# Expert stage: three maxima of each pair moved to later steps, small transfers ahead of loads, low part of turned y on GpSimd

## The diff under test

From the second iteration on the maxima run 14 steps ahead: the first iteration takes three more than its 32 (two in each of steps 22, 26 and 30), and each later iteration takes none in steps 13, 15 and 17 and two in steps 22, 26 and 30, the second of them at the end of the step. On SyncE's queue the second group's gather of outputs, the first inverses out and back, and the last shift rows are issued ahead of the loads of w_out, x2 and x2T. Turned y is copied by ScalarE a second time, in full precision, into a buffer that Q held earlier; ScalarE gives the bank free, and GpSimd subtracts the high part from the copy.

```diff
--- before.py
+++ after.py
@@ -790,11 +790,18 @@
 V_TAKEN = {9: (0,), 11: (1,), 13: (2,), 15: (3,)}
 FIRST_BEGIN = {11: (0,), 13: (1,), 15: (2,), 17: (3,)}
 FIRST_END = {12: (0,), 14: (1,), 16: (2,), 18: (3,)}
-TURN_Y_LOW = {15: (0,), 20: (1,)}
 HID_TAKEN = {17: (0,), 18: (1,), 19: (2,), 20: (3,), 23: (4,), 24: (5,), 25: (6,), 26: (7,)}
 SECOND_BEGIN = {23: (0,), 27: (1,), 29: (2,), 31: (3,)}
 SECOND_END = {24: (0,), 28: (1,), 30: (2,)}
 PV_STEP, AT_TURN = 1, 5
+MAX_SKIPPED, MAX_TWICE = (13, 15, 17), (22, 26, 30)
+
+
+def maxima_of_step(before, s):
+
+    counts = [(2 if k in MAX_TWICE else 0 if before and k in MAX_SKIPPED else 1) for k in range(STEPS)]
+    first = LEAD + (len(MAX_TWICE) if before else 0) + sum(counts[:s])
+    return range(first, first + counts[s])
 
 ORDER = ((QK, 0), (QK + 1, 1), (QK + 2, 0), (QK + 3, 1), (V, 0), (PROJ, 1), (V + 1, 0), (PROJ + 1, 1), (V + 2, 0),
          (PROJ + 2, 1), (V + 3, 0), (TURN_Y, 0), (PROJ + 3, 1), (HID, 0), (HID + 1, 1), (HID + 2, 0), (TURN_Y + 1, 1),
@@ -864,6 +871,7 @@
         acc = sb("acc", [P, T, D])
         y1 = sb("y1", [P, T, D])
         hid_full = sb("hid_full", [P, 2, S])
+        y1T = qk32[:, 0, :]
         b_hid = sb("b_hid", [P, M])
         stats, mv, rstd = sb("stats_b", [P, 6]), sb("mv_b", [P, 2, 2]), sb("rstd_b", [P, 2])
         var_eps = sb("var_eps_b", [P, 2])
@@ -890,6 +898,7 @@
         y1T_high, hid_high, hid_low = sem("y1T_high"), sem("hid_high"), sem("hid_low")
         acc_ready, stored = sem("acc_ready"), sem("stored")
         var_ready, rstd_ready = sem("var_ready"), sem("rstd_ready")
+        y1T_low = sem("y1T_low")
         dve_step = sem("dve_step")
 
         def in_order(pair_iteration):
@@ -1011,11 +1020,11 @@
                 load_v(first)
                 taken(-1, QK + 3)
                 load_qk(second)
+
+            def first_shift():
+                shift_rows(0, 0)
                 for g in (2, 3):
                     fill_stacks(g)
-
-            def first_shift():
-                shift_rows(0, 0)
                 taken(-1, V + 3)
                 load_v(expert_of(1, True))
 
@@ -1078,19 +1087,16 @@
                     if before >= 3:
                         sp.wait_ge(stored, (i - 1) // TOPK * DMA)
                     load_sums(i - 1)
+                gather_o(i, 1)
+                inverses_out(i, 0)
+                shift_rows(i, 3)
+                inverses_back(i, 0)
                 if left > 2 and even:
                     load_x2T(i + 2)
                 if before:
                     taken(i, PROJ + 3)
                 load_w_out(e_here)
                 load_x2(i)
-                gather_o(i, 1)
-                if before == 0:
-                    shift_rows(i, 3)
-                inverses_out(i, 0)
-                inverses_back(i, 0)
-                if before:
-                    shift_rows(i, 3)
                 if before and left > 2:
                     taken(i, HID + 5)
                     load_qk(e_ahead)
@@ -1239,7 +1245,7 @@
                 if n == 2:
                     pe.wait_ge(w_1_in[1], i * DMA)
                 if q == 0:
-                    pe.wait_ge(slot_taken[bank_of(TURN_Y + half)], slot_count(i, TURN_Y + half))
+                    pe.wait_ge(y1T_low, (i - 1) * (T // 2) + (half + 1))
                 bank, w_1 = slot(i, HID + n), w_a if q < 2 else w_b
                 for m in (2 * q, 2 * q + 1):
                     for c in range(C):
@@ -1286,8 +1292,9 @@
             def iteration(i, before, left):
                 for s in range(STEPS):
                     scores(i, s)
-                    if left > 1 or LEAD + s < STEPS:
-                        maxima(i, LEAD + s)
+                    ahead = [m for m in maxima_of_step(before, s) if left > 1 or m < STEPS]
+                    if ahead:
+                        maxima(i, ahead[0])
                     if before == 0 and s == 0:
                         gates.logits(1)
                     if before == 0 and s == PV_STEP + 2:
@@ -1311,6 +1318,8 @@
                             v_tile(i, t)
                     if before:
                         of_last_pair(i, s)
+                    for m in ahead[1:]:
+                        maxima(i, m)
 
             def main():
                 in_order(iteration)(pe)
@@ -1357,6 +1366,10 @@
                 bank = slot(i, TURN_Y + k)
                 act.copy(act_parts[:, 0, :, 2 * k * P:(2 * k + 2) * P],
                          bank[:].rearrange("p (c n) -> p c n", c=C)).then_inc(y1T_high, 1)
+                if due((i - 1) * (T // 2) + k):
+                    act.wait_ge(y1T_low, (i - 1) * (T // 2) + k)
+                act.wait_ge(qk_low, min((i + 2) * 4, PAIRS * 4))
+                act.copy(y1T[:], bank[:]).then_inc(slot_taken[bank_of(TURN_Y + k)], 1)
 
             def of_last_pair(i, s):
                 if s == 0:
@@ -1445,6 +1458,12 @@
                 pool.wait_ge(var_ready, n * (2 * T) + (k + 1))
                 pool.tensor_tensor(rstd[:, k % 2:k % 2 + 1], var_eps[:, k % 2:k % 2 + 1], minus_half[:], ALU.pow).then_inc(rstd_ready, 1)
 
+            def y1T_low_part(i, k):
+                pool.wait_ge(slot_taken[bank_of(TURN_Y + k)], slot_count(i, TURN_Y + k))
+                pool.tensor_tensor(act_parts[:, 1, :, 2 * k * P:(2 * k + 2) * P], y1T[:].rearrange("p (c n) -> p c n", c=C),
+                                   act_parts[:, 0, :, 2 * k * P:(2 * k + 2) * P].bitcast(F32),
+                                   ALU.subtract).then_inc(y1T_low, 1)
+
             def add_out_bias(n):
                 pool.wait_ge(x2_in, (n + 1) * DMA)
                 pool.wait_ge(rows_in, (n + 1) * DMA)
@@ -1483,12 +1502,14 @@
                 if before:
                     for t in range(3):
                         inverse_root(i - 1, t)
+                    y1T_low_part(i, 0)
                     add_lin2_bias(i, 0)
                     add_lin2_bias(i, 1)
                     hid_low_part(i, 0)
                     inverse_root(i - 1, 3)
                     hid_low_part(i, 1)
                     hid_low_part(i, 2)
+                    y1T_low_part(i, 1)
                     add_lin2_bias(i, 2)
                     add_lin2_bias(i, 3)
                     hid_low_part(i, 3)
...
@@ -1537,6 +1560,8 @@
             def full_qk(i, u):
                 if u == 0:
                     dve.wait_ge(qk_w_in, i * (2 * DMA) + 4 * DMA)
+                if u == 0 and due((i - 1) * (T // 2)):
+                    dve.wait_ge(y1T_low, (i - 1) * (T // 2))
                 if due((i + 1) * 4 + (u - 1)):
                     dve.wait_ge(qk_low, (i + 1) * 4 + (u - 1))
                 bank = slot(i, QK + u)
@@ -1587,13 +1612,6 @@
                 n, rt = i - 1, r[:, t % 2, :]
                 norm_end(n, t, y1[:, t, :], rt, 2).then_inc(y1_ready, 1)
 
-            def y1T_low_part(i, k):
-                dve.wait_ge(y1T_high, (i - 1) * (T // 2) + (k + 1))
-                bank = slot(i, TURN_Y + k)
-                dve.tensor_tensor(act_parts[:, 1, :, 2 * k * P:(2 * k + 2) * P], bank[:].rearrange("p (c n) -> p c n", c=C),
-                                  act_parts[:, 0, :, 2 * k * P:(2 * k + 2) * P].bitcast(F32),
-                                  ALU.subtract).then_inc(slot_taken[bank_of(TURN_Y + k)], 1)
-
             def second_begin(i, t):
                 n, rt = i - 1, r[:, t % 2, :]
                 dve.wait_ge(y1b_ready, n * T + (t + 1))
@@ -1630,8 +1648,6 @@
                     invert_sums(i - 1, 1)
                 if s == 8:
                     divide(i - 1, 1)
-                for k in TURN_Y_LOW.get(s, ()):
-                    y1T_low_part(i, k)
                 for t in FIRST_BEGIN.get(s, ()):
                     first_begin(i, t)
                 for t in FIRST_END.get(s, ()):
@@ -1649,8 +1665,9 @@
                 if before == 1:
                     gates.weights_in()
                 for s in range(STEPS):
-                    if left > 1 or LEAD + s < STEPS:
-                        reduce_max(i, LEAD + s)
+                    ahead = [m for m in maxima_of_step(before, s) if left > 1 or m < STEPS]
+                    if ahead:
+                        reduce_max(i, ahead[0])
                     if before == 0 and s == 0:
                         gates.choose(1)
                     if left > 1:
@@ -1660,6 +1677,8 @@
                             take_v(i, t, (before + 1) % 2)
                     if before:
                         of_last_pair(i, s, before)
+                    for m in ahead[1:]:
+                        reduce_max(i, m)
                     if s == 20:
                         invert_sums(i, 0)
                     if s == 28:
```

More of the change, by code:

```diff
@@ L1507, in main @@
                     inverse_root(PAIRS - 1, t)
+                y1T_low_part(PAIRS, 0)
                 add_lin2_bias(PAIRS, 0)
@@ L1513, in main @@
                 hid_low_part(PAIRS, 2)
+                y1T_low_part(PAIRS, 1)
                 add_lin2_bias(PAIRS, 2)
```

## The computation

```python
x = x + cross_attention(_layernorm(x), ctx)          # 8 x 512 x 256, 16 heads on 64 context rows
h = _layernorm(x)
# a gate picks 2 of 4 experts for each of the 8 sequences; each expert is an encoder layer:
qkv = h @ iw.T + ib                                  # 16 heads of 16
attn = softmax(q @ k.T / sqrt(16))                   # 512 x 512 per head
y = _layernorm(h + (attn @ v) @ ow.T + ob) * n1w + n1b
ff = relu(y @ l1w.T + l1b) @ l2w.T + l2b             # 256 -> 1024 -> 256
z = _layernorm(y + ff) * n2w + n2b
x = x + sum over the chosen experts of gate_weight * z
```

## Where the time went without the edit

| | |
|---|---|
| median of 3 runs | 1828.26 us (1828.09 to 1831.88) |
| the profiled execution, its span | 1827.56 us, 1825.8 us |
| TensorE matmul busy | 1677.3 us (92%) |
| VectorE busy | 1336.0 us (73%) |
| ScalarE busy | 986.7 us (54%) |
| GpSimd busy | 637.9 us (35%) |
| mean granted TensorE clock | 0.963 |
| TensorE waits between 500 and 1750 us: maxima for VectorE's reduction | 24.0 us, 60 times |
| output projection for VectorE's first norm | 18.1 us, 28 times |
| transposes of y for VectorE's copy of V | 9.7 us, 13 times |
| scores for the transfer of shift rows | 8.1 us, 11 times |
| hidden or second layer for VectorE's low part of turned y | 4.8 us, 15 times |

### One profiled run, no edit

How to read it: one execution, slowest core, us unless ns; L and a number is a source line. 1 busy time by engine, 2 the same in 40 slices (tenths; PEclk the granted TensorE clock), 3 DMA queues, 4 the chain that set the end, 5 groups by cost and what they waited for, 6 DMA issues and landing times.

```text
span 1825.8 us, 29249 instructions
## 1 busy us (share of the span) xinstructions
PE 1677.3 (92%) x10064; PEld 1007.6 (55%) x10064; DVE 1336.0 (73%) x2270; ACT 986.7 (54%) x1548; POOL 637.9 (35%) x596
## 2 busy tenths in 40 slices
PE   7999998887899999999999899999999998999977
PEld 2666665542464656465655555555656464645446
DVE  4899998765768676767777777777686877686724
ACT  3444444344565656556565566665656565656542
POOL 1455544610233333323243333333333233333234
PEclk9999999977999999999999999999999999999887
DMA  2455555755657575656566655657565667573431
GB/s 88 173 191 203 180 188 210 187 136 118 143 134 168 135 184 122 161 140 179 126 164 139 155 133 156 164 127 176 147 167 137 140 155 172 122 169 81 161 103 37
DMA packets 152871, 272.72 MB, mean 149 GB/s; under 512 B 24356, under 2 KB 63908, under 8 KB 150436
## 3 DMA queue, kind: packets, MB, share of 16 engines
q1 hardware_dynamic: 152740, 271.04, 57.1%
HBM read 164.54 MB, written 46.66 MB: 116 GB/s over the span
## 4 chain that ended last, share of the span: by engine, by line
PE 55%; DVE 16%; DMA 13%; issue 6%; ACT 5%; SPq 2%; POOL 2%; ACTq 0%; DVEq 0%; POOLq 0%
PE b_shared L1263 10%; DMA z_turned<-o_raw 8%; PE b_shared L1247 7%; PE b_st L1194 7%; PE b_o L1209 7%; DVE neg_max L1562 6%; PE a_bank L301 5%; PE b_max L1172 5%; PE a_scores L275 4%; DMA stack<-shift 2%; ACT prob_b L1396 2%; PE b_shared L1222 2%; DMA z_scratch<-rz_turned 1%; PE b_shared L1156 1%; PE b_shared L1146 1%
## 5 line engine op out<-in xcount | busy, mean ns | idle before, releaser
L1562 DVE TENSOR_REDUCE neg_max<-b_max 128x2 f32<-128x1024 f32 x507 | 620.3, 1223 | 288.7 <-PE b_max L1172 283.8
L1396 ACT ACTIVATE prob_b<-b_st 128x1024 f32<-128x1024 f32 x512 | 526.2, 1028 | 475.7 <-PE b_st L1194 474.5
L1446 POOL TENSOR_TENSOR rstd_b<-var_eps_b,minus_half 128x1 f32<-128x1 f32 x128 | 91.3, 713 | 564.2 <-DVE var_eps_b L1568 564.2
L1194 PE MATMUL b_st<-stack 49*128 49x512 f32 x1024 | 261.2, 506 | 23.8 <-DMA stack<-shift 13.8
L1209 PE MATMUL b_o<-prob_b,v_aug 128*32 128x512 f32 x2048 | 281.2, 622 | 0.1
L1172 PE MATMUL b_max<-stack 48*128 48x512 f32 x1014 | 232.5, 454 | 39.6 <-DVE neg_max L1562 36.7
L1194 PEld LDWEIGHTS b_st<-stack 49*128 49x128 f32 x1024 | 98.4, 187 | 240.8 <-ACT prob_b L1396 109.1
L1439 POOL TENSOR_TENSOR hid_parts<-hid_full,hid_parts 128x512 fp32r<-128x512 f32 x128 | 169.1, 1322 | 153.0 <-ACT hid_full L1380 153.0
L1263 PE MATMUL b_shared<-w,hid_parts 128*128 128x256 f32 x1536 | 202.3, 286 | 5.7 <-DVE act_parts L1593 4.8
L1263 PEld LDWEIGHTS b_shared<-w,hid_parts 128*128 128x128 f32 x1536 | 188.7, 191 | 23.0 <-issue 21.7
L1172 PEld LDWEIGHTS b_max<-stack 48*128 48x128 f32 x1014 | 99.0, 191 | 99.4 <-DVE neg_max L1562 82.0
(11 more groups left out here) (126 smaller groups left out, 2085.2 us busy)
## 6 DMA issues: line engine op xcount, KB each, us to landing
stack<-qk_parts SPq DMA_DIRECT2D x384, 128.0 KB, 5.7
w_a<-w_scratch SPq DMA_DIRECT2D x32, 1024.0 KB, 5.7
w<-w_scratch SPq DMA_DIRECT2D x64, 512.0 KB, 5.5
w_scratch<-w_parts SPq DMA_DIRECT2D x48, 512.0 KB, 3.7
w_b<-w_scratch SPq DMA_DIRECT2D x16, 1024.0 KB, 6.8
w_full<-in_w_all SPq DMA_DIRECT2D x48, 256.0 KB, 3.9
rows<-in_rows SPq DMA_DIRECT2D x16, 768.0 KB, 5.3
x2T_scratch<-x2T_parts_a SPq DMA_DIRECT2D x8, 1024.0 KB, 4.4
```

The lines of the kernel that those rows point to most:

```text
L1194: last = pe.matmul(st_banks[:, k, :], k_stack[stack_rows(h, 1), h // 2, kc * P:(kc + 1) * P], q_stack[stack_rows(h, 1), h // 2, :], start= ...
L1396: act.activation(prob[:, s % RING, :, :].rearrange("p n q -> p (n q)"), st_banks[:].rearrange("p n q -> p (n q)"), ACT.Exp).then_inc(prob_ ...
L1562: dve.tensor_reduce(neg_max[:, g, qc, half:HG:2], max_banks_of(n, m)[:], X, ALU.max, negate=True).then_inc(max_done, 1)
```

## Expected

TensorE was taken to set the pace in the expert stage. Per pair, 1.7 us gained against 2.4 us of holes: +10 us over 15 pairs, less some 6 for the clock, about 1833 us, range 1803 to 1849.

## Timing with the edit

The edit hardly moved the run time (+0.45%).

| | before | after |
|---|---|---|
| median, same chip, 10 runs each | 1828.41 us | 1835.86 us |
| ratio, 95% interval | | 1.0045 (1.0031 to 1.0060) |
| profiled execution, its span | 1827.56, 1825.8 us | 1832.46, 1830.7 us |
| TensorE / VectorE / ScalarE / GpSimd busy | 1677.3 / 1336.0 / 986.7 / 637.9 us | 1666.6 / 1305.9 / 1002.7 / 674.0 us |
| mean granted TensorE clock | 0.963 | 0.971 |

The account below looks back on a forecast made before the run.

Parts of the forecast that it names:

- the sum: Whole kernel: +10 us over 15 pairs, a steadier clock giving back some 6, so +4 to +5 us, about 1833 us.
- TensorE sets the pace, and VectorE is behind in steps 10 to 17: Expert stage: TensorE is full over most of a pair's 87 us, idle mainly in steps 10 to 17, 2.7 us per pair.
- One wait of 1.0 us stays ahead of the hidden layer: Before the hidden layer: turned y's hand-overs take about 2.8 us, other TensorE work covers 1.8 us, leaving 1.0 us idle.
- 1.7 us of idle time gained per pair: Steps 10 to 17: VectorE is relieved and its waits go, except 1.0 us; gain 1.7 us per pair.
- Three holes of 0.8 us: Ends of steps 22, 26 and 30: TensorE idles 0.8 us after each doubled maxima, on one bank pair; 2.4 us per pair.
- A steadier clock gives back some 6 us: Low granted clock costs about 1.2 us in such a pair; steadying it in about half the pairs returns some 6 us.
- Net, with the clock, +0.3 us per pair: Per pair: net 0.7 us more, +10 us over 15 pairs, before a steadier clock gives back some 6 us in all.
- The moved transfers count zero: Transfers issued earlier start z_turned earlier, but TensorE shows no wait for it, so their gain is counted as zero.
- Fifteen pairs alike: Expert stage: the net of 0.7 us more per pair was applied to all 15 pairs, giving +10 us.
- The other outcome that it named: Holes filled by VectorE starting early or the following step's other work: about 1797 us; chance of faster 0.37.

Follow-up runs that it names:

- The schedule alone: The kernel before with only the uneven schedule of maxima (tables and the TensorE and VectorE loops using it), against the kernel before: 1850.58 us, ratio 1.0149.

## Review

### Why the prediction was right in the sum, and where its steps missed

The main cause of the 7.45 us: the three maxima that were moved to the ends of steps 22, 26 and 30 leave TensorE idle behind each of them, because all maxima share one pair of banks and only one scores product lies between the second maxima of such a step and the first of the next. These holes were 1.09, 1.18 and 1.08 us in one pair. With the three products put ahead of the step's last piece of work, and nothing else changed, TensorE's waits for the reduction fell from 61.7 to 21.6 us, and the ratio to the kernel before was 0.9864 instead of 1.0045.

Figures per pair are means over the 14 pairs between the first and the last. TensorE's idle time in a stretch of steps is the stretch less its busy time, taken from pairs whose granted clock there was 1.00.

- **TensorE sets the pace, and VectorE is behind in steps 10 to 17** (said from three windows with 2.7 us idle): right. In those windows 1.1 us remain, of which 0.98 us is the wait of the next point. The schedule alone does this: with it the idle time of steps 9 to 16 fell from 2.8 to 1.2 us, while with only the low part and the transfers moved it stayed at 2.7 us.
- **One wait of 1.0 us stays ahead of the hidden layer**, for two ScalarE copies and a GpSimd subtraction instead of one copy and VectorE's: right, 0.98 us. The Trainium skill, "Trainium Kernel Development and Optimization", section "Key Constraints", says that GpSimd cannot access PSUM; by that the second copy is the price of giving the low part to GpSimd, and the trace shows the copy at 0.59 us, and GpSimd reading it and not the bank.
- **1.7 us of idle time gained per pair**: right in size. Steps 9 to 20 held 3.2 us of it before and 1.4 us after, 1.8 us less. They became 4.0 us shorter in all. Of the rest, 1.6 us is busy time, in the main that of the three moved products, of which 1.45 us come back in steps 21 to 31, and 0.6 us is the clock.
- **Three holes of 0.8 us**: the mechanism was right and the size too small, 3.35 us per pair and not 2.4. The step took one scores product of 0.50 us off the 1.28 us from the start of the reduction to the next maxima. In the trace the scores run from 1134.36 to 1134.76 and the reduction starts only at 1134.57, so no more than 0.19 us of them covers it. The Trainium skill, "PSUM — Partial Sum Buffer", section "PSUM bank collisions raise a hardware error", says that two engines cannot access the same bank within the same partition at the same time; the trace agrees: the reduction ends at 1135.80, the next maxima start at 1135.85.
- **A steadier clock gives back some 6 us** (about 1.2 us in about half of the pairs): the direction was right and the size near, though half of 15 pairs at 1.2 us would be 9 us. Before, 8 of the 14 pairs ran steps 9 to 16 at a granted clock of 0.86 to 0.93, in 23.1 to 24.4 us instead of 21.9; after, one pair did, at 0.85. Over steps 9 to 20 that is 0.6 us per pair, about 9 us in all. With the other two parts alone no pair of the 14 was below 1.00 there, and with the schedule alone one, so in these traces either way of taking VectorE's load out of steps 10 to 17 does it.
- **Net, with the clock, +0.3 us per pair**: +0.8 measured (87.21 to 88.01). The holes are 0.95 us longer than forecast; the clock, the idle time and the moved products took back about half of that.
- **The moved transfers count zero**: wrong. Alone they made the kernel 0.6% faster (ratio 0.9940), while a pair in the middle at full clock stayed as it was. The step looked at waits between 500 and 1750 us, where TensorE waits for no sum. The expert stage began 1.3 to 4.3 us earlier in the four traces with the new order. With the transfers alone the first pair took 72.3 instead of 80.9 us, and VectorE's wait for its first sums was 2.49 instead of 8.27 us.
- **Fifteen pairs alike**: only the 14 in the middle are. In the first iteration three more maxima come on top of 32, and no rest of an earlier pair fills the holes. On top of the other two parts the schedule lengthened the first pair from 71.7 to 82.7 us, which undid what the transfers had gained there. Holes and clock both had a share in it: with the other two parts alone the granted clock was 0.99 between 436 and 444 us and 1.00 between 452 and 460, in the changed kernel 0.50 and 0.68. No run tells the two shares apart. The last pair has three maxima less and no holes; its exponentials took 78.5 us instead of 82.7.

So the nearness of the sum is in part luck. The two profiled executions lie 4.9 us apart: the earlier start makes -4.3 us, the first pair +1.7, the 14 pairs in the middle +11.1, the last pair and the end -3.7. The middle lost more than forecast, because the holes are longer, and the start and the end, which the prediction put at nothing, made up for most of that. The other outcome that it named, about 1797 us if the holes are filled, is near what the kernel with the three products put earlier shows: its ratio of 0.9864 is 1804 us on the chip of the result.

What each part is worth: the transfers alone -0.6%, transfers and low part together -1.3% (ratio 0.9868), the schedule alone +1.5% (1.0149). The low part was not run by itself; 0.9868 / 0.9940 leaves it about -0.7%. Even with its holes closed in the middle pairs the schedule adds nothing to the other two: 0.9864 beside 0.9868. In the traces it gained 0.4 us in a pair of the middle (85.18 beside 85.61), 2.5 us at the start and 3.3 us in the last pair and the end, and lost 11 us in the first pair.

### What to carry to other kernels

Work moved from a step where a helper engine is behind to one where the pacing engine is full costs its own time, and a hole as well if it shares a single buffer with the next piece of its kind; before moving it, look for the shortest distance between two users of that buffer, and put the second user in the middle of the step, not at its end. Read the first and the last iteration by themselves: here the moved transfers, which changed little in the 14 iterations between, were worth 12 us in the start and the first pair. When a diff has three parts, runs of them apart tell more than the sum: here two gains of 0.6 and about 0.7% were hidden by the third part's loss.

### What the runs showed of the hardware

After a stretch in which TensorE was nearly idle the clock stayed low long beyond the stretch. In the first pair of the kernel before, and then with the transfers alone in their new order (columns as in the earlier trace rows):

```profile
428.00:436.00 8.00, 1.09 (x10) 0.44 (x6) 1.25 (x2) 1.49 (x2) 0.00 (x0) 0.81 0.69 248
436.00:444.00 8.00, 5.99 (x22) 2.07 (x22) 4.05 (x4) 2.16 (x3) 0.00 (x0) 0.50 0.69 109
444.00:452.00 8.00, 7.31 (x30) 1.98 (x28) 3.67 (x3) 3.44 (x4) 0.00 (x0) 0.50 0.20 42
```

```profile
428.00:436.00 8.00, 4.99 (x32) 1.56 (x32) 5.61 (x5) 3.71 (x4) 0.00 (x0) 1.00 0.55 187
436.00:444.00 8.00, 6.26 (x36) 1.82 (x32) 5.82 (x6) 4.58 (x5) 0.00 (x0) 0.91 1.01 223
444.00:452.00 8.00, 7.18 (x38) 3.09 (x34) 3.67 (x3) 4.22 (x6) 0.90 (x1) 0.88 0.36 64
```

TensorE was busy 1.09 of 8 us; then it ran 16 us at 0.50, the lower of its two levels (1.2 GHz), although its records show it busy 5.99 and 7.31 of 8 us. TensorE waited 7.34 us for VectorE in that stretch, and the low clock came on top: in steps 21 to 31 of this pair its 102 records, the same work in both kernels, were busy 23.44 us at a mean clock of 0.66, and 18.39 us at 0.93 with the transfers alone, where the longest such wait was 1.6 us.
